# A third PSUM bank for the down chunks, and group 1's first products in another order, in a gated feed-forward kernel

**Trace summary.** How to read it: one execution, slowest core, us unless ns; L and a number is a source line. 1 busy time by engine, 2 the same in 40 slices (tenths; PEclk the granted TensorE clock), 3 DMA queues, 4 the chain that set the end, 5 groups by cost and what they waited for, 6 DMA issues and landing times.

```text
span 288.4 us, 6749 instructions
## 1 busy us (share of the span) xinstructions
PE 261.6 (91%) x2061; PEld 251.7 (87%) x2061; DVE 207.9 (72%) x438; ACT 155.3 (54%) x336; POOL 93.4 (32%) x159
## 2 busy tenths in 40 slices
PE   7599969898989899898989898989989898999993
PEld 2489969898989899898989898989989898999993
DVE  5755586787877777787868787777778787887721
ACT  2436744655664656455566557465655556655500
POOL 5114280706243251708070524425070805100000
PEclk9999979999999999999999999999999999999999
DMA  6999999583939669594939393875859281921123
GB/s 239 375 348 378 330 310 223 127 194 89 230 83 203 143 143 199 123 205 129 200 103 209 94 229 98 186 160 142 201 126 201 70 187 38 216 58 48 30 74 72
DMA packets 45600, 49.11 MB, mean 170 GB/s; under 512 B 7665, under 2 KB 40050, under 8 KB 43762
## 3 DMA queue, kind: packets, MB, share of 16 engines
q0 software_dynamic: 5904, 27.20, 37.8%
q1 hardware_dynamic: 38642, 19.86, 27.2%
q10 hardware_dynamic: 1008, 1.44, 1.4%
HBM read 37.27 MB, written 11.21 MB: 168 GB/s over the span
## 4 chain that ended last, share of the span: by engine, by line
DVE 40%; ACT 23%; PE 19%; issue 14%; DMA 3%; ACTq 1%; DVEq 0%
DVE h L574 21%; ACT silu L393 11%; DVE h_split L581 9%; PE bank L788 9%; ACT h_split L354 7%; ACT xt_hi L354 5%; PE bank L744 4%; PE bank L693 3%; DMA x_ring<-x_first_dram 3%; DVE um_mix L557 2%; DVE x_ring L589 2%; DVE w L564 2%; PE bank L704 2%; DVE um L552 2%; PE bank L731 1%
## 5 line engine op out<-in xcount | busy, mean ns | idle before, releaser
L788 PE MATMUL bank<-h_split,down_t 128*128 128x256 f32 (+1 forms) x1408 | 192.1, 284 | 15.1 <-DVE x_ring L589 14.9
L788 PEld LDWEIGHTS bank<-h_split,down_t 128*128 128x128 f32 (+1 forms) x1408 | 178.2, 191 | 18.5 <-DVE x_ring L589 17.9
L354 ACT ACTIVATE h_split<-h 128x512 fp32r<-128x512 f32 (+2 forms) x97 | 58.3, 601 | 105.8 <-DVE h L574 102.7
L574 DVE SCALAR_TENSOR_TENSOR h<-bank,gate_up_scale,silu 128x256 f32<-128x256 f32 (+1 forms) x176 | 77.6, 478 | 24.8 <-ACT silu L393 23.6
L581 DVE TENSOR_TENSOR h_split<-h,h_split 128x512 fp32r<-128x512 f32 x96 | 68.7, 716 | 35.0 <-ACT h_split L354 35.0
L302 POOL TENSOR_TENSOR xt_lo<-x_ring,xt_hi 128x256 fp32r<-128x256 f32 x60 | 42.9, 740 | 130.1 <-ACT xt_hi L354 130.1
L393 ACT ACTIVATE silu<-bank,gate_up_scale 128x256 f32<-128x256 f32 (+1 forms) x176 | 73.0, 460 | 3.6 <-PE bank L744 3.5
L744 PE MATMUL bank<-w,ag_pair 128*128 128x256 f32 (+1 forms) x330 | 54.4, 284 | 2.2 <-DVE w L564 2.2
L744 PEld LDWEIGHTS bank<-w,ag_pair 128*128 128x128 f32 (+1 forms) x330 | 45.5, 189 | 2.4 <-issue 2.4
L589 DVE SCALAR_TENSOR_TENSOR x_ring<-bank,down_scale,x_ring 128x256 f32<-128x256 f32 x64 | 30.4, 475 | 7.3 <-PE bank L788 7.3
L325 POOL DMA_DIRECT2D ag_pair<-ag_split_dram x56 | 28.0, 501 | 5.8 <-PE bank L744 2.4
(11 more groups left out here) (84 smaller groups left out, 118.7 us busy)
## 6 DMA issues: line engine op xcount, KB each, us to landing
ag_pair<-ag_split_dram POOLq DMA_DIRECT2D x56, 344.0 KB, 6.6
x_ring<-x_in_dram SPq DMA_DIRECT2D x120, 64.0 KB, 4.9
out_dram<-x_ring SPq DMA_DIRECT2D x120, 64.0 KB, 2.7
h_split<-w_gu_dram POOLq DMA_DIRECT2D x3, 1024.0 KB, 12.1
down_t<-w_down_dram POOLq DMA_DIRECT2D x4, 704.0 KB, 6.7
ag_split_dram<-ag_parts SPq DMA_DIRECT2D x4, 512.0 KB, 10.0
h_split<-w_gu_dram POOLq DMA_DIRECT2D x2, 704.0 KB, 18.0
ag_split_dram<-ag_parts SPq DMA_DIRECT2D x2, 352.0 KB, 6.7
```

What stands on the lines that cost most here:

```text
L354: return nc.scalar.activation(dst, src, ACT.Copy)
L574: last = nc.vector.scalar_tensor_tensor(h[0:size, s % 2, at], up_ps[s % 2][0:size, at], gu_scale[0:size, 1, n:n + 1], silu[0:size, s % 2, ...
L788: last = nc.tensor.matmul(y_ps[q % 2], down_t[0:size, c, n, :], h_split[0:size, g % 2, part, n, :], start=start, stop=stop)
```

**Timings so far.**

- time, median of 3 runs: 288.71 us (288.48 to 291.45)
- the profiled execution: its time, its span: 290.24 us, 288.4 us
- TensorE (PE) busy: 261.6 us, 91%
- VectorE (DVE) busy: 207.9 us, 72%
- ScalarE (ACT) busy: 155.3 us, 54%
- GpSimd (POOL) busy: 93.4 us, 32%
- chain that ended last: DVE 40%, ACT 23%, PE 19%, issue 14%
- granted TensorE clock, 40 to 50 us / rest of the loop: 0.84 / 1.00

**Computes.**

```python
Bx  = einsum('bni,bri->bnr', x, B[ids])        # adapters: 8, rank 16
c   = einsum('bnr,bor->bno', Bx, A[ids])       # scaling 1
gate = (c @ gate_w.T) * gate_s ; up = (c @ up_w.T) * up_s      # 512 -> 1376
out = x + ((silu(gate) * up) @ down_w.T) * down_s              # 1376 -> 512
```

**Modification.** Down chunks take banks 4, 5 and 7 in turn and need the bank emptied of chunk q-3; w moves into the second half of bank 6, beside u. In the start, group 1's mask, split, ranks and w come earlier in the lists of all three engines, a wait of `spread_u(1)` goes (down chunk 2, the first to use bank 7, has it now), and the first 7 down products of group 0 are issued ahead of group 1's first gates.

```diff
-        y_ps = [bank[4][:, 0:GT], bank[5][:, 0:GT]]
-        u_ps, w_ps = bank[6][:, 0:GT], bank[7][:, 0:GT]
+        y_ps = [bank[n][:, 0:GT] for n in (4, 5, 7)]
+        u_ps, w_ps = bank[6][:, 0:GT], bank[6][:, GT:2 * GT]
...
@@ ScalarE, start @@
             pick_copy(3)
+            um_high(1)
             take_gate(0, 3)
             pick_copy(4)
             x_high(2)
-            um_high(1)
+            split_high(0, 3)
+            w_high(1)
+            take_gate(0, 4)
             pick_copy(5)
-            split_high(0, 3)
-            take_gate(0, 4)
-            w_high(1)
             split_high(0, 4)
...
@@ VectorE @@
-                nc.vector.scalar_tensor_tensor(x_c, by_batch(y_ps[q % 2]), down_scale[:, c:c + 1], x_c,
+                nc.vector.scalar_tensor_tensor(x_c, by_batch(y_ps[q % 3]), down_scale[:, c:c + 1], x_c,
...
-            make_h(0, 3)
             mask_u(1)
             um_low(1)
+            make_h(0, 3)
             split_low(0, 3)
+            w_low(1)
             make_h(0, 4)
-            w_low(1)
             split_low(0, 4)
...
@@ TensorE @@
             def spread_u(g):
                 if g == 1:
                     pe.wait_ge(consts_ready, 1)
-                    pe.wait_ge(first_ag_copied, 2 * NC)
...
                     if start:
-                        reached(pe, y_ready, q - 1)
+                        reached(pe, y_ready, q - 2)
                         if q == 0:
                             pe.wait_ge(ag_lo_ready, 2 * NC)
+                        if q == 2:
+                            pe.wait_ge(first_ag_copied, 2 * NC)
...
-                    last = nc.tensor.matmul(y_ps[q % 2], down_t[0:size, c, n, :], h_split[0:size, g % 2, part, n, :],
+                    last = nc.tensor.matmul(y_ps[q % 3], down_t[0:size, c, n, :], h_split[0:size, g % 2, part, n, :],
...
             first_pick_products(3)
+            down_ranks(1, route_of(1))
             gate_up(0, 3, None)
             first_pick_products(4)
-            down_ranks(1, route_of(1))
-            first_pick_products(5)
             gate_up(0, 4, None)
             spread_u(1)
             gate_up(0, 5, None)
+            first_pick_products(5)
             load_route(2)
...
                 for c in range(NS):
+                    first = SLICES[c] // 2
+                    if g == 1 and c == 0:
+                        down(0, 0, first)
                     gate_up(g, c, route)
...
-                    first = SLICES[c] // 2
-                    down(g - 1, done, first)
+                    if g > 1 or c > 0:
+                        down(g - 1, done, first)
```

**Outcome.** Slower: a run takes 1.2% more time than it did.

The changed kernel took 293.1 us (median of 4, 292.48 to 293.3) against 288.7 us (median of 4, 288.48 to 291.45): ratio 1.0119, 95% interval 1.0069 to 1.0169. These four are 1.2% slower, where 286.3 us was forecast. The size and even the sign of this number can't be understood without one fact that only later runs showed: both kernels have executions of several lengths, from about 287 to 295 us, and all four of the changed kernel here were long ones; ratios compare each kernel's executions within 1.5% of its own fastest. Two later repeats of the same changed kernel gave 0.9963 (0.9924 to 1.0002) and 0.996 (0.9918 to 1.0002).

The account below looks back on a forecast made before the run. The prediction took the steady period of 15.68 us as closed between ScalarE and VectorE, with TensorE alone setting the time at the end: 288.7 - 1.5 (start) - 0.9 (tail) = 286.3 us, range 284.9 to 288.4.

Parts of the forecast that it names:

- The bank waits are slack in the steady groups: Steady groups: twelve of TensorE's fourteen bank waits (14.9 us in all) give nothing; TensorE stops about as long at the gates.
- At the start 1.5 us are gained: Start: group 1's first gates come 2 to 3 us sooner, ending ScalarE's 1.45 us wait for the second; 1.5 us taken.
- At the tail 0.9 us are gained: End, where TensorE alone sets the time: about 1.2 us less to catch up, 0.9 taken; last down products need the last low part.

**Why the prediction was wrong.**

**Main cause of the measured loss.** The changed kernel took 293.1 us for 288.7 us before because the load of group 3's x landed late, so that ScalarE stood 3.19 us for it, and because the granted clock was at 1.2 GHz twice. That is what the one profiled execution of the four shows; the other three have its length. Its parts are shown by two traces of the same changed kernel, a long execution (span 291.6 us) and a short one (286.1 us), compared by ScalarE's copies of x, one for each group. Of the 5.5 us between them 1.49 lie where group 0's ranks and the weight products run with the clock at 0.50 (13.6 to 17 us), 3.03 where ScalarE waits for x, and 0.94 behind that wait, where TensorE, after 4.12 us of idleness, multiplies at 0.50. Against the kernel before (span 288.4 us) the short execution is 2.3 us ahead, so that the long one is 3.2 us behind. That the late load, and not the new order as such, makes the wait is shown by moving that load ahead of the last third of a store: the profiled execution then had the early low clock (1.49 us) but no wait for x, and a span of 287.4 us. All ten executions took 287.0 to 290.32 us, where the changed kernel had 10 of 24 above 292 us; on that same chip it was 2 of 10, so that the count alone would be weak.

**"The bank waits are slack in the steady groups": right.** The prediction gave nothing for twelve of the fourteen waits, since TensorE would stop as long at the gates. The 14.9 us of its waits for an emptied bank vanished; 8.7 us of waits for h appeared at the gates in the short execution (12.3 us in the long one, 4.1 of them the stall behind x), and 4.2 us more stand elsewhere in TensorE's list, for nothing that the profile shows. The period went from 15.68 to 15.69 us, with TensorE busy for 14.47 us of it before and 14.52 after. With the three banks alone, start order as before, the time was unchanged (ratio 1.0005, 0.9954 to 1.0056). The loop is closed between ScalarE and VectorE, and TensorE waits for it at one place or another.

**"At the start 1.5 us are gained": right in kind, but for another reason, and its size hangs on the clock.** The prediction moved group 1's first gates 2 to 3 us forward, so that ScalarE's wait of 1.45 us for the second gates would go. In the short execution the first gates start 28.80 us behind the first copy of x (38.36 - 9.56), before 30.08 us (39.80 - 9.72): 1.3 us sooner. Group 4's copy of x starts at 64.16 us and before at 66.39; taken from each kernel's first copy (9.56 and 9.72 us) that is 2.07 us. But the profile before has TensorE at 0.50 from 40 to 43 us, behind its 2.2 us of waiting. An execution of the old start order (with the three banks alone) stood idle as long, kept the clock full, and had no wait of ScalarE for the second gates: the 1.45 us were the price of the low clock. There group 4's copy came 55.20 us behind the first (64.53 - 9.33), against 54.60 with the new order: a gain of 0.6 us. The other 1.5 us are that fall of the clock. Three of the four profiled executions of the old start order have it, and none of the seven of the new one, in which TensorE waits only 0.7 us before group 1's first gates (short execution); so losing the fall may be what the change is worth most for, though so few profiles don't prove it.

**"At the tail 0.9 us are gained": right in kind, too large.** The prediction took 0.9 of 1.2 us that TensorE has less to catch up. From the start of group 13's copy of x to that of the last emptying of a bank it takes 75.85 us in the short execution, 75.78 in the long one and 76.47 before: 0.6 to 0.7 us. The end of the span behind it is longer with three banks: 4.82 us in the short execution for 4.43 us before, 4.82 to 4.85 us in all six profiles with three banks and without filler products, 4.43 to 4.49 us in the three with two. That leaves 0.2 to 0.3 us; why the end is longer is not shown.

**The step that failed** is one that was put at nothing without a reason: that what ScalarE needs at its earlier point would be there. Beside the early fall of the clock (1.49 us) it is what stands between the forecast 286.3 us and the measured 293.1: 3.03 us of waiting and 0.94 us of slow products behind it. The prediction moved ScalarE's chain forward and looked only at what TensorE and VectorE send it. Its copy of group 3's x also needs a load that nobody waited for before: it landed at 45.5 us (issued 39.9, 5.6 us on the way) and was needed at 50.70. The change took that slack from both ends. The need moved to about 48.2 us (in the short execution the copy starts at 48.46, with the last piece landing at 40.8 + 7.7 = 48.5 us; it comes 14.08 us behind group 2's copy, where profiles with x in time have 13.83 to 13.90). And x's last pieces came next to the four copies of adapter rows: in the long execution pieces ahead of them took 2 to 5 us, pieces issued among them 8.6 to 10.4 us. With no slack left, 1.5 us of late start is enough; in the long execution x's last piece went out at 42.7 us, behind the copies' start at 41.96. Holding the rows back until x was in brought a piece of x that goes out at 42.2 us from 8.6 to 3.9 us and removed the wait for x, but made TensorE stand 2.65 us for the rows. The Trainium skill, "DMA: Bandwidth & Descriptors", section "Queues, rings and completion order", says that each DMA engine takes turns between the queues that have work for it; the trace agrees in that a 64 KB piece on one queue took 4.2 us ahead of, and 10.4 us amid, the 344 KB copies on another.

**Whether the change brings on the early fall of the clock is open.** At 13.6 us the changed kernel and the one before have run the same instructions and TensorE has stood idle for the same 2.1 us; one execution then shows 0.50 and another 1.00, of the same changed kernel too. Yet without filler five of six profiles of the new start order have the fall and none of three of the old one: few, but not even. The Trainium skill, "TensorE: Matmul & The Clock Gate", section "What's actually happening", says that how many matmuls run slow at a kernel's start varies between runs of one kernel. The two traces show such a difference between executions too, but at another place: at 13.6 us, behind a start at full clock. With the idle stretch filled the profiled execution kept 1.00, and nine of ten times lay under 291 us; the one of 294.63 us was not profiled. In the three profiles of the changed start order without held or moved loads that show the late x the early clock is low, and in the two without the late x (the filled one among them) it is full. So the early fall goes with the late load, but that it brings it on is argued, not proven: in the long trace x's last piece goes out at 42.7 us and the row copies at 41.96, in the short one at 40.8 and 40.87, so that the later start also changes which goes out first.

**What stays open** is how often each kernel falls into long executions, and so what the change is worth. Over three chips the kernel before had 10 of 75 executions above 292 us (median 289.64), the changed one 6 of 20 on two of them (median 288.96), and 4 of 4 in the first comparison. Its shortest executions are 0.1 to 0.8 us under the shortest of before on the same chips (287.76 for 287.88, 287.12 for 287.91), which fits the 0.6 us at the start and the 0.2 to 0.3 us at the tail. Long executions are not the new order's alone: three of ten with the three banks and the old order lay above 292 us as well, and no trace shows what they wait for. No run shows the changed kernel slower by itself when x is in time.

**What to carry to other kernels.**

When a chain is to start earlier, list everything that its instructions take in, the loads that nobody waits for now above all, with the slack of each (landing against use): 2 us of an earlier start against 5.2 us of slack would have looked safe and was not, since the load itself went out later and behind another one. A queue's order of issue in the start phase is part of the schedule: with one load of 512 KB put ahead of part of a store, none of ten executions was long. A wait at a low granted clock is worth reading twice: the 1.45 us that the prediction meant to gain were gone in an execution with the clock full, the order unchanged. And a few executions of each kernel can all fall on one side: where times come in groups, repeat before believing a difference of 1%, and compare profile with profile of the same kind.

**What the runs showed of the hardware.**

The same instructions after the same idle stretch of 2.1 us ran at 2.4 GHz in one execution and at 1.2 GHz, for some 3 us, in another. That was 1.49 us by itself; the execution in which the load was late too, and the clock fell again behind that wait, had a span 5.5 us longer. Behind 2.2 us of idleness before group 1's first gates the clock fell as well in the profiled execution before, and not in that of the three banks with the old order. A 64 KB load took between 2.2 and 10.4 us from issue to landing within 5 us of the same execution, and one issued at 42.2 us took 8.6 us beside four copies of 344 KB and 3.9 us without them.
